# Graph stage of a graph and expert layer rearranged: affine part folded into weights, neighbours' part made ahead of the adjacency product, softplus by absolute value, gate on raw rows

## What was changed

- gamma and beta are folded into the weights once: `w_fold` is [W_self + W_neigh, W_neigh] with rows times gamma, plus a constant that two small matmuls bring in. The rows u = (x - mu) * rstd are turned, 1.0 is added in the evacuation (`u_out`), and one 256-column product gives both the own part and the neighbours' part.
- The neighbours' part, scaled by the degree (`sv`), goes into the product with the adjacency; its result is copied (`g_t`), turned back and combined. The product is issued in two halves.
- Softplus(v) is max(v, 0) + ln(1 + exp(-|v|)); before, it was ln(1 + exp(min(v, 40))) + max(v - 40, 0).
- The gate multiplies the turned raw rows x1 by centred gate weights; the scale of the second normalisation and the bias are applied by VectorE to the logits. The bias's matmul goes.
- The two experts' weights come from two exponentials (`gap2`, `e8`) with no GpSimd step.
- GpSimd is left with a token counter and the scatter; `affine`, `add_over`, `residual` and `weights` are gone. The residual sum is on VectorE (`first_sum`).
- Every engine's pipeline has a new order and depth; the expert weights are prepared two turns later.

```diff
-            def affine(g):          # GpSimd
-                pool.tensor_tensor(xn_s[g.par][:], u_rows[g.par][:], per_tile(gamma_b[:], D), ALU.mult)...
-                pool.tensor_tensor(xn_s[g.par][:], xn_s[g.par][:], per_tile(beta_b[:], D), ALU.add)...
-            def add_over(g):
-                pool.tensor_tensor(xr_s[g.par][:], xr_s[g.par][:], over[g.par][:], ALU.add).then_inc(over_added, 1)
-            def residual(g):
-                pool.tensor_tensor(pay[g.par][:, :, 0:D], sp[g.par][:], xr_s[g.par][:], ALU.add).then_inc(x1_ready, 1)
...
-            def weights(g):
...
+            def count_tokens(g):
+                after(pool, scattered[g.par], 16 * T * g.turn)
+                pool.tensor_tensor(pay[g.par][:, :, TOKEN].bitcast(I32), pay[g.par][:, :, TOKEN].bitcast(I32), step4[:],
+                                   ALU.add).then_inc(token_ready, 1)
...
-            pipeline(pool, B, 4, graphs, between=between)
+            pipeline(pool, B, 1, graphs)
...
+            def u_out(g):           # ScalarE
+                act.activation(u_t[g.par][:], bank_x[:], ACT.Identity, bias=1.0).then_inc(u_t_ready, 1)
+            def parts_out(g, half):
+                act.wait_ge(v_made, 2 * g.n + half + 1)
                 act.wait_ge(sdeg_ready, g.n + 1)
...
+                both = (bank_p, bank_g)[half][:].rearrange("p (t k d) -> p t k d", t=2, k=2)
+                act.activation(p_s[g.par][:].rearrange("p (t d) -> p t d", t=T)[:, 2 * half:2 * half + 2, :],
+                               both[:, :, 0, :], ACT.Copy)
+                for k in range(2):
+                    t = 2 * half + k
+                    last = act.activation(sv[g.par][:, t, :], both[:, k, 1, :], ACT.Copy,
                                           scale=s_deg[g.par][:, 0, t:t + 1])
...
+                act.activation(soft[g.par][:], soft[g.par][:], ACT.Exp, scale=-1.0).then_inc(exp_ready, 1)
+                act.activation(soft[g.par][:], soft[g.par][:], ACT.Ln, bias=1.0).then_inc(ln_ready, 1)
...
+            def graphs(g0, g1, g2, g3, g4, g5):     # ScalarE, each under its "if"
+                evacuate(g2, 2); softplus(g4); evacuate(g2, 3); gate_exp(g5); parts_out(g3, 1); u_out(g2)
+                sum_rows(g1); degree_guess(g2); second_guess(g4); evacuate(g1, 0); evacuate(g1, 1); x1_out(g4)
+                first_guess(g0); second_normalise(g4); parts_out(g2, 0); lead_x(g4)
...
             def combine(g):         # VectorE
...
-                dve.tensor_scalar(pre_c[g.par][:], pre[g.par][:], BOUND, None, ALU.min)
-                dve.tensor_scalar(over[g.par][:].rearrange("p t d -> p (t d)"), pre[g.par][:], BOUND, 0.0,
-                                  ALU.subtract, ALU.max).then_inc(pre_ready, 1)
+                dve.tensor_scalar(soft[g.par][:].bitcast(I32), pre[g.par][:].bitcast(I32), 0x7FFFFFFF, None,
+                                  ALU.bitwise_and).then_inc(abs_ready, 1)
+                dve.scalar_tensor_tensor(out=xo[g.par][:], in0=pre[g.par][:], scalar=0.0,
+                                         in1=xr_s[g.par][:].rearrange("p t d -> p (t d)"),
+                                         op0=ALU.max, op1=ALU.add).then_inc(xo_ready, 1)
+            def first_sum(g):
+                dve.tensor_tensor(pay[g.par][:, :, 0:D], soft[g.par][:].rearrange("p (t d) -> p t d", t=T),
+                                  xo[g.par][:].rearrange("p (t d) -> p t d", t=T), ALU.add).then_inc(x1_ready, 1)
...
             def choose(g):
-                yield from s.then(dve.tensor_copy(lo, logits_p))
+                first = dve.tensor_tensor(lo, logits_p.rearrange("p (t e) -> p t e", t=T), each(norm2[i][:, 1, :], E), ALU.mult)
+                yield from s.then(dve.tensor_tensor(lo, lo, per_tile(gate_bias[:], E), ALU.add))
...
-            def graphs(g0, g1, g2, g3, g4):         # VectorE
+            def graphs(g0, g1, g2, g3, g4, g5):
+                product_out(g4)
+                weave(g5 and second_root(g5), g3 and scale_rows(g3))
+                combine(g4)
+                weave(g5 and choose(g5), g1 and normalise(g1))
+                split(g5); degrees(g2); first_sum(g4)
+                weave(g4 and second_norm(g4), g0 and statistics(g0))
+                weave(g5 and place(g5), g5 and share(g5))
...
+            def own_and_neighbours(g, half):        # TensorE
+                for k in range(2):
+                    t = 2 * half + k
+                    last_mm = pe.matmul((bank_p, bank_g)[half][:, k * 2 * D:(k + 1) * 2 * D],
+                                        u_t[g.par][:, t * P:(t + 1) * P], w_fold[:], start=True, stop=True)
+            def product(g, half):
+                pe.wait_ge(v_ready, 2 * g.n + half + 1)
+                pe.wait_ge(adj_t_ready, T * g.n + 2 * half + 2)
+                for t in range(2 * half, 2 * half + 2):
+                    last_mm = pe.matmul(bank_z[:], sv[g.par][:, t, :], adj_t[g.par][:, t, :], start=(t == 0), stop=(t == T - 1))
+            def turn_back(g):
+                pe.wait_ge(g_t_ready, g.n + 1)
+                for t in range(T):
+                    last = pe.transpose(bank_z[:, t * P:(t + 1) * P], g_t[g.par][:, t * P:(t + 1) * P], ident[:])
...
-            def graphs(g0, g1, g2, g3, g4, g5):     # TensorE
-                product(g2); count_rest(g5); turn_adj(g0, 0); count_before(g4); turn_xn(g1); turn_adj(g0, 1)
-                turn_adj(g0, 2); neighbour_part(g2); turn_x2(g3); gate(g3); own_part(g1); turn_adj(g0, 3)
+            def graphs(g0, g1, g2, g3, g4):
+                turn_adj(g0, 0); turn_adj(g0, 1); turn_x1(g3); turn_back(g2); own_and_neighbours(g1, 0); gate(g3)
+                count_rest(g4); turn_adj(g0, 2); turn_adj(g0, 3); own_and_neighbours(g1, 1); turn_u(g0)
+                product(g1, 0); count_before(g3); product(g1, 1)
```

More of the change, by code:

```diff
@@ L129, in gnn_moe_kernel @@
         pre = pair_of("pre", [P, T * D])
-        pre_c = pair_of("pre_c", [P, T * D])
-        over = pair_of("over", [P, T, D])
-        sp = pair_of("sp", [P, T, D])
+        soft = pair_of("soft", [P, T * D])
+        xo = pair_of("xo", [P, T * D])
         pay = pair_of("pay", [P, T, ROW])
@@ L367, in load_again, with load @@
             def load_again(g):
-                after(sp_e, x1_ready, g.n - 1)
+                after(sp_e, xo_ready, g.n - 1)
                 sp_e.dma_start(xr_s[g.par][:], x_v[g.n]).then_inc(xr_in[g.par], 16)
-            def load(g0, g1):
+            def load(g0, g1, g2, g3):
                 if g0:
                     load_graph(g0)
-                if g1:
-                    load_again(g1)
+                if g3:
+                    load_again(g3)
             def load_rest(i):
                 if i == 0:
[L380 to L383, removed]
+                    for dst, src in ((gamma_c[:], gamma.unsqueeze(1)), (beta_c[:], beta.unsqueeze(1)),
+                                     (w_self_s[:], w_self), (w_cat[:, D:2 * D], w_neigh), (w_gate_s[:], w_gate),
+                                     (gate_in[:, 0, :], b_gate.partition_broadcast(P)),
+                                     (gate_in[:, 1, :], bias_gate.partition_broadcast(P))):
                         sp_e.dma_start(dst, src).then_inc(consts_in, 16)
@@ L392, in load_rest @@
                     sp_e.dma_start(sorted_rows[DUMMY:DUMMY + P, :], blank_rows[:]).then_inc(pads_out, 16)
-            pipeline(sp_e, B, 2, load, between=load_rest)
+            pipeline(sp_e, B, 4, load, between=load_rest)
             sp_e.wait_ge(tab_ready, 2)
@@ L534, in scatter, with graphs @@
                         pay[g.par][:, t, :], None).then_inc(scattered[g.par], 16)
[L536 to L551, removed]
+            def graphs(g0):
+                count_tokens(g0)
+                scatter(g0)
             constants()
-            pool.wait_ge(consts_in, 16 * 7)
-            pipeline(pool, B, 4, graphs, between=between)
+            pool.wait_ge(pool_c, POOL_ALL)
+            pool.wait_ge(dve_c, DVE_PEAK)
+            pool.partition_all_reduce(peak_all[:], peak2[:], P, RMAX).then_inc(peak_ready, 1)
+            pipeline(pool, B, 1, graphs)
             for n in range(TILES):
@@ L589, in evacuate @@
                 if t == 0:
-                    after(act, z_made, g.n - 1)
+                    after(act, product_made, g.n - 1)
                 act.activation(adj_t[g.par][:, t, :], bank_a[t % 2][:], ACT.Copy,
@@ L614, in p_out @@
[L614 to L617, removed]
+            def u_out(g):
+                act.wait_ge(u_t_made, g.n + 1)
+                after(act, v_made, 2 * (g.n - 1))
+                act.activation(u_t[g.par][:], bank_x[:], ACT.Identity, bias=1.0).then_inc(u_t_ready, 1)
+            def parts_out(g, half):
+                act.wait_ge(v_made, 2 * g.n + half + 1)
+                act.wait_ge(sdeg_ready, g.n + 1)
+                if half == 0:
+                    after(act, pre_ready, g.n - 1)
+                    after(act, product_made, g.n - 1)
```

(176 more changed lines are left out.)

238 lines of the change are left out of this document (92 added, 146 removed).

## The computation

```python
def gnn(x, adj, gamma, beta, W_self, W_neigh):
    mu = mean(x, -1); var = mean(square(x - mu), -1)
    xn = (x - mu) * rsqrt(var + LN_EPS) * gamma + beta
    s_out = where(d_out != 0, rsqrt(d_out), 0)      # d_out = sum(adj, axis=1)
    s_in = where(d_in != 0, rsqrt(d_in), 0)         # d_in = sum(adj, axis=2)
    L = eye - s_out[:, :, None] * adj * s_in[:, None, :]
    return softplus(xn @ W_self + einsum('bij,bjf->bif', L, xn) @ W_neigh)

def ffn(x, Wg, bg, bias, W1, b1, W2, b2):
    topk_vals, topk_idx = top_k(x @ Wg + bg + bias, 2)
    combine = (one_hot(topk_idx, 8) * softmax(topk_vals)[..., None]).sum(axis=1)
    y = einsum('teh,ehd->ted', relu(einsum('td,edh->teh', x, W1) + b1), W2) + b2
    return einsum('ted,te->td', y, combine)

x = x + gnn(layernorm(x), adj, ...)
x = x + ffn(layernorm(x), ...)
```

## The kernel as it stood

| | before |
|---|---|
| median of 3 runs | 541.58 us (535.51 to 543.36) |
| profiled execution, time | 542.37 us |
| profiled execution, span | 540.6 us |
| TensorE busy | 402.1 us (74%) |
| VectorE busy | 419.5 us (78%) |
| ScalarE busy | 348.5 us (64%) |
| GpSimd busy | 277.0 us (51%) |
| mean DMA rate | 105 GB/s |
| chain of waits: TensorE, VectorE, issue | 36%, 29%, 16% |

### One profiled run, no edit

How to read it: one execution, slowest core, us unless ns; L and a number is a source line. 1 busy time by engine, 2 the same in 40 slices (tenths; PEclk the granted TensorE clock), 3 DMA queues, 4 the chain that set the end, 5 groups by cost and what they waited for, 6 DMA issues and landing times.

```text
span 540.6 us, 13817 instructions
## 1 busy us (share of the span) xinstructions
PE 402.1 (74%) x3753; PEld 318.7 (59%) x3753; DVE 419.5 (78%) x1556; ACT 348.5 (64%) x872; POOL 277.0 (51%) x459
## 2 busy tenths in 40 slices
PE   2798557766867877697697671349998899999991
PEld 2325435644754665476365540348888888888880
DVE  2438798779768877977887779639998899999991
ACT  4616576666666666566666552049888889888880
POOL 6303146655744665575456646605555555555552
PEclk9959698588678768867877685559999999999996
DMA  7920334144233413333311100144555533433300
GB/s 227 311 76 10 108 117 138 62 135 137 86 111 116 152 52 132 131 88 108 125 50 43 58 20 21 60 137 123 152 181 172 154 112 104 117 102 76 76 17 1
DMA packets 51156, 56.74 MB, mean 105 GB/s; under 512 B 5904, under 2 KB 39338, under 8 KB 51125
## 3 DMA queue, kind: packets, MB, share of 16 engines
q1 hardware_dynamic: 45110, 43.67, 26.9%
q0 software_dynamic: 6016, 12.74, 6.8%
HBM read 39.80 MB, written 18.41 MB: 108 GB/s over the span
## 4 chain that ended last, share of the span: by engine, by line
PE 36%; DVE 29%; issue 16%; SPq 10%; DMA 3%; ACT 3%; POOL 1%; DVEq 1%; POOLq 0%; ACTq 0%
PE bank_g L1094 5%; PE bank_l L1111 5%; PE bank_a L1211 3%; PE bank_a L1213 3%; PE bank_a L1212 3%; DVE ky L861 3%; PE bank_x L1102 2%; DVE u_rows L772 2%; SPq L412 2%; DVE z_t L799 2%; SPq L391 2%; DVE st L823 2%; SPq L409 2%; SPq L413 2%; DVE st L753 2%
## 5 line engine op out<-in xcount | busy, mean ns | idle before, releaser
L559 POOL DMA_INDIRECT out_dram<-yo,rows_in x92 | 90.4, 982 | 89.7 <-DVE yo L1027 70.3
L532 POOL DMA_INDIRECT sorted_rows<-pay,slot x64 | 65.4, 1022 | 27.2 <-issue 14.6
L717 ACT ACTIVATE w_two<-w_all 128x768 f16 x92 | 77.7, 845 | 0.8 <-issue 0.2
L1014 DVE SCALAR_TENSOR_TENSOR hl<-bank_a,hh 128x512 f16<-128x512 f32 x92 | 62.6, 681 | 8.8 <-ACT hh L712 8.7
L1211 PE MATMUL bank_a<-xt,w_two 128*128 128x128 f16 x368 | 67.4, 221 | 1.4 <-ACT w_two L717 1.4
L1094 PE MATMUL bank_g<-w_neigh_s,z_t 128*128 128x128 f32 x128 | 27.7, 384 | 53.6 <-DVE z_t L799 53.6
L1079 PE MATMUL bank_z<-adj_t,sxn 128*128 128x512 f32 x128 | 67.5, 676 | 0.0
L1212 PE MATMUL bank_a<-xt,w_two 128*128 128x128 f16 x368 | 67.4, 221 | 0.0
L1213 PE MATMUL bank_a<-xt,w_two 128*128 128x128 f16 x368 | 67.4, 221 | 0.0
L712 ACT ACTIVATE hh<-bank_a 128x512 f16<-128x512 f32 x92 | 54.9, 597 | 18.7 <-PE bank_a L1213 16.8
L1062 PE MATMUL bank_a<-ident,adj_s 128*128 128x128 f32 x256 | 48.7, 328 | 15.4 <-DMA adj_s<-in_adj_dram 10.0
(11 more groups left out here) (234 smaller groups left out, 1356.1 us busy)
## 6 DMA issues: line engine op xcount, KB each, us to landing
adj_s<-in_adj_dram SPq DMA_DIRECT2D x16, 1024.0 KB, 6.5
rows_in<-sorted_rows SPq DMA_DIRECT2D x92, 130.0 KB, 2.1
x_s<-in_x_dram SPq DMA_DIRECT2D x16, 256.0 KB, 2.9
xr_s<-in_x_dram SPq DMA_DIRECT2D x16, 256.0 KB, 2.7
sorted_rows<-blank_rows SPq DMA_DIRECT2D x29, 130.0 KB
out_dram<-yo,rows_in POOLq DMA_INDIRECT x92
w1f<-in_L_ffn_W_dram SPq DMA_DIRECT2D x1, 1024.0 KB
sorted_rows<-pay,slot POOLq DMA_INDIRECT x64, 2.6
```

Of the source, the lines that this page charges most:

```text
L532: pool.indirect_dma_start(sorted_rows[:, :], bass.IndirectOffsetOnAxis(ap=slot[g.par][:, t:t + 1], axis=0), pay[g.par][:, t, :], None).the ...
L559: pool.indirect_dma_start(out_rows, bass.IndirectOffsetOnAxis(ap=rows_in[:, n % RING, TOKEN:TOKEN + 1].bitcast(I32), axis=0), yo[n % U][:] ...
L717: act.activation(w_two[g.out][:, 1, 0:ACT_PARTS].rearrange("p i h -> p (i h)"), w_all[:, bass.ds(e, 1), 0:ACT_PARTS, :].rearrange("p e i h ...
L1014: dve.scalar_tensor_tensor(out=hl[g.par][:], in0=bank_h[g.par][:], scalar=0.0, in1=hh[g.par][:], op0=ALU.max, op1=ALU.subtract).then_inc(h ...
```

## On the chip

The edit saved 11.2% of the run time.

| | before | after |
|---|---|---|
| median | 538.75 us (4 runs, 535.51 to 543.36) | 477.19 us (4 runs, 473.79 to 480.8) |
| ratio | | 0.888, 95% interval 0.883 to 0.894 |
| span of the profiled execution | 540.6 us | 477.6 us |
| TensorE, VectorE, ScalarE, GpSimd busy | 402.1, 419.5, 348.5, 277.0 us | 370.2, 384.6, 344.3, 169.8 us |
| mean DMA rate | 105 GB/s | 119 GB/s |

The account below looks back on a forecast made before the run. No engine full; a loop of handovers, VectorE busiest, bounds the 18.6 us round. Work 13.4, gaps 2 and waits 0.9 make 16.3 us; 2.3 us x 16 rounds saves 37, giving 505 us, 8 in 10 between 483 and 529.

Parts of the forecast that it names:

- VectorE held back by GpSimd: In each graph's round, GpSimd's four 128x512 passes stretch VectorE's small steps by an estimated 3.5 us, most of which goes.
- the sum of VectorE's round: VectorE's work per graph 15.2 - 3.5 + 1.7 = 13.4 us; with 2 us gaps and 0.9 waits, 16.3 us.
- gaps between dependent steps: On VectorE in the new round: 2 us between steps that depend on each other, counted towards the 16.3 us.
- the gate's wait: Wait for the gate, which stood behind the second normalisation: about 3 us, to go once it multiplies raw rows.
- the ends: At the pipeline's ends: greater depth costs a few us, counted as within the error of the 37 us saving.
- the expert stage: The stage after the per-graph rounds: claimed untouched by the change.
- TensorE's work: TensorE in each round: a 128-column product after the adjacency is traded for four transposes, about even.
- The loop of three in-order queues: Choice, count, second half product, turn back, combine: queues wait for each other, round 19.5 us, kernel 556; no separate chance.

## Review

### Why the forecast was right in direction and too small

**The main cause of the outcome is that GpSimd's four 128x512 passes per graph are gone, and with them the stops of VectorE.** With four such passes put back on scratch data, waited for by nothing, the changed kernel took 529.9 us instead of 477.2. The old kernel, in its old order, took 488.9 us instead of 539.8 once the passes were taken off GpSimd (with gamma and beta left out). So, measured from either side, the passes are worth 51 to 53 of the 62 us. In the trace of the kernel before, a VectorE step of 0.16 us on four columns took 1.24 us and ended 0.02 us after the GpSimd pass it had met; 3.8 us of one round (the work of one graph) were lost so, 4.2 us on the average of eight. The Trainium skill, page "SBUF — State Buffer", section "Who interferes with whom", says that a VectorE step with two inputs in SBUF contends with a GpSimd instruction that reads SBUF, that one in a 2-port mode contends with GpSimd too, and that whoever comes first holds the shared pair of ports for its whole instruction. The traces here agree: a step waits for the end of the pass, not for a share of it. A faster TensorE is no rival: the granted clock rose from 0.82 to 0.88 over the span, but with the passes put back VectorE was busy 115.5 of 125 us and hardly waited for TensorE.

**Right: VectorE held back by GpSimd.** The prediction read this from one row (1.108 us against 0.18) and put it at 3.5 us a round; the timeline shows 4.2. It was the right mechanism, taken somewhat too small.

**The step that failed: the sum of VectorE's round.** The prediction had 13.4 us of work, 2 us of gaps between dependent steps and 0.9 us of waits, 16.3 us in all, 2.3 less than the 18.6 of the old round. In eight middle rounds VectorE had 15.2 us of work and 3.6 us of idle time in 18.8 before, and 12.5 of work and 2.7 of idle time in 15.2 after. So 3.6 us a round were saved, not 2.3. The work was put 0.9 us too high: the stops were 4.2 us and not 3.5, and the work that came to VectorE was, by the difference, about 1.4 us and not 1.7. The 2 us of gaps had no row behind them, and the old round refutes them: 15.2 us busy and 3.2 us of waits on TensorE leave 0.2 us of 18.6, because steps of independent graphs alternate on the engine. In the new round the idle time was 1.7 us of waits for the scatter and 1.0 of all other kinds, so its total of 2.7 came near the forecast's 2.9 by luck: a wait that nobody had foreseen filled the place of gaps that were not there.

**Wrong: the gate's wait as a gain of about 3 us a round.** The prediction said that the gate would no longer stand behind the second normalisation and that the wait for it, about 3 us, would go. Before, VectorE's wait for the logits was 8.4 us in 7 rounds, 1.2 us each; the 3.2 us a round that it waited for TensorE were for the most part the wait for the neighbours' part. Both waits went (0.2 us a round are left), but the gate's was worth no round time in the changed kernel: with the gate put back behind the normalisation a round took 14.69 us against 14.61, and the kernel lost 9.6 us, 8.0 of them at the end of the stage. The new wait for the scatter, told next, had taken its place. With the scatter's wait removed by another order, the same step back cost 41.8 us, though I read part of that as the place of the slots' computation in the new loop. In the forecast's own sum the 3 us hardly count: idle time falls there from 3.4 to 2.9 us.

**Missed: a new loop that set the round.** Before, the scatter's landing cost GpSimd at most 0.5 us a time from 120 to 250 us. After, the first sum waits for it on VectorE, about 1.7 us a round: the slots (where each token's row is to land) are computed last in VectorE's order and the sum comes early in the next, so scatter and landing have less than a round. Computing the slots ahead of the sum took the kernel to 455.0 us and a round to 13.20 us.

**Missed: the ends.** The forecast reckoned with a few us lost where the stage fills and drains. Instead the first copy of the adjacency product came 1.1 us earlier and the end of the stage got 5.6 us shorter. Of the 63.0 us between the two spans 55.6 are in the rounds (15 times 3.7, where the forecast had 16 times 2.3), 6.7 at the two ends and 0.7 in the expert stage.

**Right: the expert stage; open: TensorE.** The expert stage kept its length (181.7 us against 182.4, from its first turned rows to the end of the span). TensorE's work was forecast about even; over the eight middle rounds it was busy 14.0 us a round before and 11.8 after, but at a granted clock of 0.77 and then 0.86, and no run parts less work from the faster clock. The loop of three in-order queues, feared for 556 us, did not come: the loop that set the round went through the scatter.

### What to carry to other kernels

A busy VectorE is not all work: look for the same small instruction at two durations (0.19 and 1.24 us here) and for a GpSimd pass that ends with it. Each GpSimd pass like these (128x512, in SBUF) may then cost VectorE almost its whole length, so "off-loading" 1.28 us of GpSimd that VectorE does in 0.69 can be a loss even where nobody waits for it. And before a wait is priced, ask which other loop is nearly as long: taking the gate's wait away was worth nothing per round until the scatter's wait was gone too, and a step that frees a buffer should be ordered so that its landing has a full round.

### What the hardware showed that was not expected

The scatter's landing was long only where it met the loads. The windows of after, 2 us each (clock, DMA share, GB/s at the end):

```profile
196.00:198.00 2.00, 2.00 (x22) 1.85 (x22) 1.90 (x10) 2.00 (x8) 1.60 (x2) 1.00 0.37 133
...
200.00:202.00 2.00, 0.56 (x8) 0.26 (x7) 1.79 (x10) 0.41 (x2) 0.00 (x0) 1.00 0.96 361
202.00:204.00 2.00, 1.23 (x2) 0.64 (x3) 0.26 (x3) 2.00 (x7) 0.00 (x0) 0.76 1.09 370
```

and what the load queue issued just then:

```profile
197.35 0.37 SPq L363 DMA_DIRECT2D adj_s<-in_adj_dram  x1
197.99 0.37 SPq L368 DMA_DIRECT2D xr_s<-in_x_dram  x1
199.60 0.37 SPq L360 DMA_DIRECT2D x_s<-in_x_dram  x1
```

The last piece of the scatter was handed over at 197.36 us and landed 6.5 us later, beside 1.5 MB of loads issued from 197.35 us on, with the DMA engines full at 361 to 370 GB/s. In the run with the gate put back behind the second normalisation the last piece of the same graph starts at the same time, but the loads are issued 2.5 us later, and the piece landed 2.5 us after its issue:

```profile
197.36 0.96 POOL L494 DMA_INDIRECT sorted_rows<-pay,slot  x1 [0.30 <-issue]
```

```profile
199.91 0.37 SPq L363 DMA_DIRECT2D adj_s<-in_adj_dram  x1
```

Over the whole traces the views of the tile `sorted_rows` give these times from issue to landing (minimum/median/maximum), after:

```profile
DMA to landing us min/median/max: 2.0/2.4/7.1
```

and with the gate put back:

```profile
DMA to landing us min/median/max: 2.0/2.5/4.0
```

These lines also count the expert stage's reads of that tile, and in after the landings of half of the scatters are not traced; so of the scatters only the largest value can be read from them. Looked up one by one, the last pieces of four graphs in after landed 6.7 to 7.1 us after their issue, and the first three pieces of each graph, as far as they are traced, mostly 2.4 to 3.3. The pattern holds over the ten graphs of after whose scatter fell among the loads of the adjacency. In eight of them the load was issued within 0.8 us of the last piece, and the first sum then waited 1.7 to 2.9 us. In the other two it was issued 1.9 and 3.0 us behind it, and the sum did not wait. After the last of these loads one sum of four still waited, 1.1 us. That fits the missing wait in the run with the gate put back. That the overlap in time is the cause of the long landing is read from the traces; no run changed the loads alone.
